# New homes for two loads, eight weight groups left to the next stage, and every sixth gate and up tile as one float32 product

**Profile.** How to read it: one execution, slowest core, us unless ns; L and a number is a source line. 1 busy time by engine, 2 the same in 40 slices (tenths; PEclk the granted TensorE clock), 3 DMA queues, 4 the chain that set the end, 5 groups by cost and what they waited for, 6 DMA issues and landing times.

```text
span 464.7 us, 9758 instructions; the slowest of 8 cores (456.7 to 464.7 us)
## 1 busy us (share of the span) xinstructions
PE 375.9 (81%) x3832; PEld 327.3 (70%) x3832; DVE 335.0 (72%) x509; ACT 265.7 (57%) x793; POOL 193.9 (42%) x199
## 2 busy tenths in 40 slices
PE   3939798568779947998989989989988994349996
PEld 2918787566558747897979888879978883337565
DVE  2787717576986689989889777667787775353895
ACT  1526633445467403866786887877877771253471
POOL 0453002176767422296395555546533100400552
PEclk9867889788888989999999999999999998576999
DMA  7999960223999999999999999999999879990001
GB/s 194 329 340 307 347 239 1 76 92 23 77 84 85 85 87 156 117 87 87 86 89 86 87 89 92 144 83 85 89 87 87 78 242 305 337 305 0 2 0 45
DMA packets 20577, 60.80 MB, mean 131 GB/s; under 512 B 5538, under 2 KB 6050, under 8 KB 20020
## 3 DMA queue, kind: packets, MB, share of 16 engines
q0 software_dynamic: 5760, 20.97, 53.6%
q1 hardware_dynamic: 11394, 37.08, 24.3%
q10 hardware_dynamic: 3378, 2.14, 1.9%
HBM read 122.57 MB, written 0.52 MB: 265 GB/s over the span
## 4 chain that ended last, share of the span: by engine, by line
PE 31%; DVE 14%; ACT 8%; DMA 7%; issue 2%; POOL 2%; DVEq 0%; ACTq 0%; POOLq 0%
PE g_bank L1725 10%; PE g_bank L1726 9%; DMA early<-in_f_router 7%; DVE g_bank L1502 5%; ACT g_bank L1633 4%; ACT g_E L1667 2%; PE g_bank L1780 2%; DVE WL L299 1%; PE f_bank L319 1%; PE g_bank L1798 1%; DVE g_low_INV L1484 1%; PE f_bank L321 1%; PE f_bank L320 1%; PE g_bank L1744 1%; PE g_bank L1791 1%
## 5 line engine op out<-in xcount | busy, mean ns | idle before, releaser
L1633 ACT ACTIVATE g_bank<-g_bank,tables_ST 128x128 f32<-128x128 f32 x292 | 80.4, 361 | 31.5 <-PE g_bank L1726 31.0
L299 POOL TENSOR_TENSOR WL<-ring,WH 128x512 fp32r<-128x512 f32 x49 | 66.7, 1373 | 75.7 <-ACT WH L290 75.5
L1725 PE MATMUL g_bank<-g_low_XH,ring 128*128 128x128 f16 x768 | 91.9, 219 | 7.1 <-DVE g_bank L1502 2.8
L1726 PE MATMUL g_bank<-g_low_XL,ring 128*128 128x128 f16 x768 | 91.7, 219 | 0.0
L1502 DVE TENSOR_TENSOR g_bank<-g_bank,tables_ST 128x512 f32<-128x512 f32 x117 | 76.4, 692 | 18.3 <-PE g_bank L1726 17.4
L290 ACT ACTIVATE WH<-ring 128x512 fp32r<-128x512 f32 x105 | 62.6, 627 | 42.0 <-PEq L173 14.8
L1725 PEld LDWEIGHTS g_bank<-g_low_XH,ring 128*128 128x128 fp8e4 x768 | 74.4, 98 | 11.8 <-DVE g_bank L1502 4.8
L299 DVE TENSOR_TENSOR WL<-ring,WH 128x512 fp32r<-128x512 f32 x56 | 59.7, 1098 | 23.9 <-ACT WH L290 23.7
L1726 PEld LDWEIGHTS g_bank<-g_low_XL,ring 128*128 128x128 fp8e4 x768 | 75.1, 98 | 1.1 <-issue 1.0
L1725 PE MATMUL g_bank<-g_CH,ring 128*128 128x128 f16 x512 | 62.9, 219 | 6.1 <-ACT g_bank L1633 4.6
L1502 DVE TENSOR_TENSOR g_bank<-g_bank,tables_STO 128x512 f32<-128x512 f32 x79 | 52.9, 694 | 19.4 <-PE g_bank L1726 18.9
(11 more groups left out here) (348 smaller groups left out, 790.7 us busy)
## 6 DMA issues: line engine op xcount, KB each, us to landing
ring<-in_g_stream POOLq DMA_DIRECT2D x40, 512.0 KB, 88.3
ring<-in_m_stream SPq DMA_DIRECT2D x26, 512.0 KB, 19.3
ring<-in_f_stream SPq DMA_DIRECT2D x24, 512.0 KB, 18.5
ring<-in_a_stream SPq DMA_DIRECT2D x8, 512.0 KB, 15.8
residual<-in_x SPq DMA_DIRECT2D x4, 256.0 KB, 6.9
early<-in_a_read SPq DMA_DIRECT2D x1, 1024.0 KB, 10.7
early<-in_m_read SPq DMA_DIRECT2D x1, 1024.0 KB, 4.9
early<-in_g_scale_rows SPq DMA_DIRECT2D x1, 1024.0 KB, 14.3
```

The costliest lines, as they stand in the source:

```text
L299: eng.tensor_tensor(self.WL[n % PART_SLOTS][:, :], self.tile(name, t), f32(self.WH[n % PART_SLOTS][:, :]), ALU.subtract).then_inc(self.lo_ ...
L1633: last = act.activation(dst[:, j, :], src[:, j, :], ACT.Copy, scale=ratio(c, k)[:, j:j + 1])
L1725: pe.matmul(bank[:, cols], codes[:, cols], high[:, k, :], start=k == 0 and j == 0, stop=False, skip_group_check=True)
L1726: mm = pe.matmul(bank[:, cols], codes[:, cols], low_part[:, k, :], start=False, stop=True, skip_group_check=True)
```

**Starting point.**

| | us |
|---|---|
| time, median of 3 runs | 469.62 (467.05 to 472.86) |
| time of the profiled execution | 466.48 |
| its span, slowest core (0) | 464.7 |
| spans of the 8 cores | 456.7 to 464.7 |
| PE / DVE / ACT / POOL busy | 375.9 / 335.0 / 265.7 / 193.9 |

**Task.**

```python
x = x + xattn(layernorm(x), pos, ctx)      # read, 16-head attention, write; then the second layer:
    gate = einsum('bli,oi->blo', g_in, mlp_in_w[0])    # 512 -> 2048; mlp_in_w is ctx_1024
    up   = einsum('bli,oi->blo', u_in, mlp_in_w[1])
    mlp_out = silu(gate) * up                          # then write: 2048 -> 512 and side outputs
x = x + gqa(layernorm(x))                  # third: 32 heads of 128, 8 kv heads, 4-bit codes
    w = (qw - 8) * repeat(scales, 128, axis=0)         # for q, k, v and o
    softmax(causal(rope(q) @ rope(k).T / sqrt(128))) @ v, then @ w_o
x = x + ffn(layernorm(x))                  # last: top 2 of 16 experts of rank 64
    base = x @ base_w.T + base_b;  hidden = x @ A.T;  logits = x @ router_w.T
    out = base + 0.5 * einsum(combine(top2(softmax(logits))), hidden, B)
```

**Change tried.** Every sixth tile of the gate and up products (4, 10, 16, 22, 28 of 32) is direct: neither copied nor subtracted, multiplied once as float32 with the unsplit activations. Fourteen loads of codes are issued in stage m, one every three tiles, where it was 24 with one every two tiles; the other ten follow at the start of g. The output scale rows go over the g stage's input parts XH and XL, after the last projection tile, and are split later. The router's matrix gets a packed tensor at the place of "early" and is loaded where the output scale rows were. Of the f groups, the last eight are issued in f and no longer in g.

```diff
--- before.py
+++ after.py
@@ -85,6 +85,8 @@
 PART_CODES = CODE_TILES // CODE_LOADS * NT
 CODE_SLOTS = G_TILES // CODE_TILES
 TABLES = 5 * 16
+F_LEFT = 8
+CODES_IN_M = 14
 
 
 def gqa_tables(arena):
@@ -190,6 +192,7 @@
 
         self.low_of, self.freed, self.first_group, self.first_float, self.is_codes = [], [], {}, {}, []
         codes, lows = 0, {False: 0, True: 0}
+        self.directs = [0]
         for name, (dram, tiles, is_codes) in streams.items():
             self.first_group[name], self.first_float[name] = len(self.freed), len(self.low_of)
             for g in range(tiles // (CODE_TILES if is_codes else GROUP)):
@@ -199,6 +202,7 @@
                     self.freed.append([(self.codes_used, codes)])
                 else:
                     for t in range(g * GROUP, (g + 1) * GROUP):
+                        self.directs.append(self.directs[-1] + self.direct(name, t))
                         if self.direct(name, t):
                             self.low_of.append((self.used, len(self.low_of) + 1))
                             continue
@@ -210,6 +214,8 @@
 
     def direct(self, name, t):
 
+        if name == "m":
+            return t < 8 * M_BLOCKS and t % 6 == 4
         if name != "f" or t >= F_BLOCKS * KD:
             return False
         return t % 2 == 1 if ROUTING[0] <= t < ROUTING[1] else t % 3 == 2 and t > 3
@@ -233,12 +239,12 @@
             for sem, count in self.freed[q - RING]:
                 eng.wait_ge(sem, count)
 
-    def load(self, eng, name):
+    def load(self, eng, name, left=0):
 
         names = list(self.streams)
         at = names.index(name) + 1
         end = self.first_group[names[at]] if at < len(names) else len(self.freed)
-        until = min(end + RING, len(self.freed))
+        until = min(end + RING, len(self.freed)) - left
         for q in range(self.issued, until):
             if self.is_codes[q]:
                 continue
@@ -295,7 +301,7 @@
         if self.direct(name, t) or by_pool != (eng.engine == mybir.EngineType.Pool):
             return
         n = self.first_float[name] + t
-        eng.wait_ge(self.hi_done, n + 1 - sum(self.direct(name, x) for x in range(t)))
+        eng.wait_ge(self.hi_done, n + 1 - self.directs[n])
         eng.tensor_tensor(self.WL[n % PART_SLOTS][:, :], self.tile(name, t), f32(self.WH[n % PART_SLOTS][:, :]),
                           ALU.subtract).then_inc(self.lo_done[by_pool], 1)
 
@@ -1001,14 +1007,12 @@
             codes = 0
             for n in range(4, M_TILES):
                 st.low(pool, "m", n)
-                if 2 * codes + 5 <= n - 6:
+                if codes < CODES_IN_M and 3 * codes + 5 <= n - 6:
                     st.load_codes(pool, codes)
                     codes += 1
                 if JOIN_AT <= n < JOIN_AT + C * JOIN_EVERY and (n - JOIN_AT) % JOIN_EVERY == 0:
                     cols = slice((n - JOIN_AT) // JOIN_EVERY * FEAT, ((n - JOIN_AT) // JOIN_EVERY + 1) * FEAT)
                     pool.tensor_tensor(R[:, cols], R[:, cols], H[:, cols], ALU.add).then_inc(joined, 1)
-            for j in range(codes, RING):
-                st.load_codes(pool, j)
             pool.wait_ge(joined, C)
             write.pool(pool)
 
@@ -1136,8 +1140,11 @@
                     elif n >= 2:
                         pe.wait_ge((silu_done, unit_done)[o], n - 1)
                     for k in range(4):
-                        st.product(pe, "m", 8 * n + 4 * o + k, YH[:, 4 * o + k, :], YL[:, 4 * o + k, :], bank,
-                                        k == 0, k == 3)
+                        if st.direct("m", 8 * n + 4 * o + k):
+                            st.direct_product(pe, "m", 8 * n + 4 * o + k, F[o][:, k * P:(k + 1) * P], bank, k == 0, k == 3)
+                        else:
+                            st.product(pe, "m", 8 * n + 4 * o + k, YH[:, 4 * o + k, :], YL[:, 4 * o + k, :], bank,
+                                       k == 0, k == 3)
                         if n and o == 0 and k == 3:
                             turn_unit(n - 1)
 
@@ -1190,14 +1197,14 @@
         ROWS_EARLY = EARLY_BYTES // (4 * P)
         SN = [ar.shared("SN0", env["early"], EARLY_BYTES), ar.sb("SN1", [P, N_QKV * 2 - ROWS_EARLY, P])]
         SNR = [ar.over(f"SN{n}", f"SNR{n}", [P, SN[n].shape[1], P], F32R) for n in range(2)]
-        SNO = ar.over("SN0", "SNO", [P, O_CHAINS, NT])
-        SNOR = ar.over("SN0", "SNOR", [P, O_CHAINS, NT], F32R)
         high_rows = ar.sb("high_rows", [P, 8, P], F32R)
         xn = env["H"]
         norm = Norm(s, ar, R, xn, env["row_stats"])
         low = Arena(nc, "g_low_", env["parts_at"], env["after_parts"])
         XH = low.sb("XH", [P, KD, P], F16)
         XL = low.sb("XL", [P, KD, P], F16)
+        SNO = low.over("XH", "SNO", [P, O_CHAINS, NT])
+        SNOR = low.over("XH", "SNOR", [P, O_CHAINS, NT], F32R)
         ST, STO, rt, mask, sel = env["tables"]
         INV = low.sb("INV", [P, N_QKV, KD, 4])
         INVO = low.sb("INVO", [P, 4 * O_CHAINS, NH])
@@ -1371,7 +1378,7 @@
         SPLIT_ROWS = (9, 44, 56)
         AT_SCORES = (118, 148, 166, 184, 202, 222, 242, 262)
         SCORES, MAX, EXP, INVERT, NORMALISE, TURN, COPY, VALUES, HIGH, LOW = 0, 1, 4, 8, 10, 18, 20, 23, 25, 28
-        LOAD_O_ROWS = ENDED[7] + 12
+        LOAD_O_ROWS, ROUTER = ENDED[N_QKV - 1] + 3, ENDED[7] + 12
 
         def step(i, k):
 
@@ -1379,9 +1386,8 @@
 
         SUM = [step(i + 1, 14) for i in range(NKV - 1)] + [step(NKV - 1, 32)]
         SUM_ADD = [at + 3 for at in SUM]
-        SPLIT_O = [step(i, 14) for i in range(3, NKV)] + [step(NKV - 1, 20)]
+        SPLIT_O = [step(NKV - 1, at) for at in (-4, 0, 4, 14, 18, 22)]
         SUMS_SCALED, ZERO_O = SUM_ADD[-1] + 2, SUM_ADD[-1] + 8
-        ROUTER = ZERO_O + 10
 
         bc = lambda ap: ap.unsqueeze(1).broadcast_to([ap.shape[0], REP, P])
         flat = lambda ap: ap.rearrange("p a n -> p (a n)")
@@ -1390,7 +1396,7 @@
         def _(sp):
             sp.dma_start(SN[0][:, :, :], t["g_scale_rows"][:, 0:ROWS_EARLY, :]).then_inc(rows_loaded, 16)
             sp.dma_start(SN[1][:, :, :], t["g_scale_rows"][:, ROWS_EARLY:, :]).then_inc(rows_loaded, 16)
-            st.load(sp, "g")
+            st.load(sp, "g", F_LEFT)
 
         @block.gpsimd
         def _(pool):
@@ -1462,6 +1468,8 @@
             ratios(0, slice(0, FIRST_SETS))
             pool.tensor_copy(ident16[:, :], ident[:, :]).then_inc(mask_set, 1)
             pool.tensor_copy(mask16[:, :], mask[:, :]).then_inc(mask_set, 1)
+            for j in range(CODES_IN_M, RING):
+                st.load_codes(pool, j)
             items = [(CODE_TILES * (j - RING + 1), lambda j=j: st.load_codes(pool, j)) for j in range(RING, CODE_SLOTS)]
             items += [(SPLIT_ROWS[n], lambda n=n: split_rows(n)) for n in range(3)]
             items += [(SPLIT_O[m], lambda m=m: split_step(3 + m // 3, m % 3)) for m in range(6)]
@@ -1638,12 +1646,12 @@
                 act.activation(XS_high[:, :], score_bank[:, 0:P], ACT.Copy).then_inc(xs_high, 1)
 
             def load_o_rows():
+                act.wait_ge(st.codes_used, last_tile(N_QKV - 1) + 1)
+                act.dma_start(SNO[:, :, :], t["g_scale_rows_o"]).then_inc(o_rows_loaded, 16)
+
+            def load_router():
                 act.wait_ge(zero_done, ropes_until(2 * ROWS_EARLY // 4 - 1))
-                act.dma_start(SNO[:, :, :], t["g_scale_rows_o"]).then_inc(o_rows_loaded, 16)
-
-            def load_router():
-                act.wait_ge(zero_o_done, O_CHAINS)
-                act.dma_start(env["early"][:, :, 0:AR], t["f_router"]).then_inc(env["router_loaded"], 16)
+                act.dma_start(env["router"][:, :, :], t["f_router"]).then_inc(env["router_loaded"], 16)
 
             def copy_raw(c):
                 act.wait_ge(zero_done, ropes_until(c))
@@ -1853,7 +1861,7 @@
         s = Stage(nc, ctx, "f_")
         banks = s.banks
         ar = Arena(nc, "f_", env["after_parts"], env["end"])
-        A = ar.shared("A", env["early"], EARLY_BYTES)[:, :, 0:AR]
+        A = ar.shared("A", env["router"], EARLY_BYTES)
         xn = env["H"]
         norm = Norm(s, ar, R, xn, env["row_stats"], taken=True)
         XH = ar.sb("XH", [P, KD, P], F32R)
@@ -2098,7 +2106,8 @@
         weights.place_parts(arena)
 
         early = nc.alloc_sbuf_tensor_at("early", [P, KD, P], F32, offset=arena.next)
-        env = {"early": early, "row_stats": row_stats, "router_loaded": nc.alloc_semaphore(name="router_loaded"),
+        router = nc.alloc_sbuf_tensor_at("router", [P, KD, AR], F32, offset=arena.next)
+        env = {"early": early, "router": router, "row_stats": row_stats, "router_loaded": nc.alloc_semaphore(name="router_loaded"),
                "m_read_loaded": nc.alloc_semaphore(name="m_read_loaded"), "R": R, "H": H, "ident": ident, "weights": weights, "out_stored": nc.alloc_semaphore(name="out_stored"),
                "tables_loaded": nc.alloc_semaphore(name="tables_loaded"), "tables_at": (end - TABLE_BYTES) // 32 * 32,
```

(6 more changed lines are left out.)

**After the run.** Faster: a run takes 5.2% less time than it did.

The changed kernel takes 446.0 us (median of 4 runs, 443.9 to 446.9) and the kernel before, beside it, 470.8 us (467.1 to 472.9): a ratio of 0.948 with a 95% interval of 0.940 to 0.955, 24.8 us less. The forecast was 451.5 with a range of 443 to 460. The profiled executions differ less, 464.7 against 443.6 us of span.

The account below looks back on a forecast made before the run. It blamed waits on the sync engine's weight issuing, the late router and the second layer's unit products. Passage 8.5, router 5, clock 2 and second layer 2.5 make about 18 us off 469.6: 451.5 us, range 443 to 460.

Parts of the forecast that it names:

- The passage: Third stage to last: the sync engine still issues last-stage weights; with eight groups left for later, 8.5 us gained.
- The eight groups left come in time: Last stage: the eight groups are first needed by tile 32, some 30 us on, and arrive in time.
- The router: Last stage: its matrix lands 32.61 us after issue and the first side product waits; loading it early gains about 5 us.
- Loaded early, it leaves only copy and subtraction: Router's matrix before the first side product: early loading leaves only these two operations, gaining about 5 us.
- The clock: Slices from 395 to 430 us: granted clock 0.5 to 0.7 around idle times; half the dip gone gives 2 us.
- The second layer: Five splits less and fewer GpSimd descriptor jobs give back about 4 us, of which 2 to 3 us net.
- As the code stream keeps the DMA engines full up to 371 us, not all of it reaches the end: Second layer: of about 4 us given back, only 2 to 3 us net reach the end.
- the wait for the vector engine: Second layer: TensorE waits 8.4 us for unit products; fewer splits and descriptor jobs should give back about 4 us.
- A plain product: Second layer: each of five plain products costs TensorE some 0.3 us more, judged by those of the last stage.
- The spacing of the codes: Second layer: fewer descriptor jobs on GpSimd, with five splits less, should give back about 4 us together.
- The way to no gain: Output scale rows take 32.61 us, their splits hold GpSimd 15 us or more; time near 468 us; within 2%: chance 0.06.

**Why the prediction was right, and where it was wrong.**

**The main cause, shown.** The last stage was held back by two things that both stood in the stream of its own weights: SyncE, which could not reach the barrier before it had issued all 24 groups, and the router's matrix, written in 320-byte pieces, which landed 31 to 33 us after its issue. With both put back in the changed kernel it took 460.7 us, with only the router's late load in small pieces put back 461.2, with only the issuing of all 24 groups put back 459.2, and with neither 446.0. So about 14.7 us of the gain come from the two together, and either alone gives 1.5 us or nothing (the kernel before took 466.4 us beside the first of these runs and 467.2 beside the next two, so that a difference of 1 us between them means little).

The remaining 5.7 us (466.4 for the kernel before, less 460.7) come from the other moves, and they reach the end by a detour. With both put back, the second and third stages were 3.0 and 1.3 us shorter than in the kernel before, yet the last stage began at 398.9 us in both (medians), when SyncE was through its list. But the router was issued 3.6 us sooner and landed 3.1 us sooner, so that the side product followed the start of the stage by 11.2 us and not 15.3, and what came behind took 44.3 us and not 47.2.

**The passage: right.** The prediction took 8.5 us for the wait at the barrier between the third stage and the last. Over the eight cores the passage fell from 10.5 to 1.7 us, by 8.8. With all 24 groups issued in the third stage again it rose to 15.8 us, and on every core the last stage began 1.1 us after SyncE's last issue.

**The eight groups left come in time: right.** In the last stage of the changed kernel no engine of any core waits for a load, where the router alone had 7.0% of the chain that ended last.

**The router: right in size, incomplete in cause.** About 5 us were expected; the stretch to the first side product fell from 15.3 to 10.6 us, by 4.7. But the step "Loaded early, it leaves only copy and subtraction" credits the earlier load, and that was not needed: issued at its old, late place but written in one piece of 5,120 bytes to a partition, the matrix landed in 8.6 to 11.7 us and the kernel took 446.1 us. Written there with the old pitch, 2,048 pieces of 320 bytes, it landed in 31.3 to 33.0 us. Whether the early load in small pieces would have done it too, no run shows. The packets say where the time went: the pieces themselves took 3.1 us of each DMA engine (2.6 us packed), and between 2,048 pieces some 2,080 rows of weights of 4,096 bytes went through. An estimate fits this: spread over 16 DMA engines, 2,048 pieces are 128 for each; 31.5 us / 128 is 0.25 us for a piece, and at the 315 GB/s that core 0 moved before, between 389 and 402 us, a row of weights takes an engine 4,096 / (315 / 16) = 208 ns. So each small piece passed at about the rate at which one row of weights passes. The Trainium skill, "DMA: Bandwidth & Descriptors", section "Queues, rings and completion order", says that each engine takes turns between its queue rows, a packet at a time; the trace agrees, with about one row of weights to each piece. Its section "Specifications" also names 512 bytes as the smallest piece at line rate; as the pieces' own transfers took 3.1 us against 2.6, a lower rate of small pieces has next to no part in the 20 us.

**The clock: right, slightly small.** Half of the dip was to be worth 2 us. From the first side product to the end the median fell from 47.2 to 44.2 us, 3.0 less, and the granted clock of 416 to 430 us went from 0.66 to 1.00 on core 0. With the router late and in small pieces the side product waited 12 us more than with the packed matrix loaded as late; the clock was at 0.50 to 0.57 between 402 and 416 us, and the same work took 47.2 us.

**The terms are not independent: missed.** The sum listed 8.5 and 5 us as if each could be had by itself. It came out because the change did both, and in that it was lucky: with the router's load left as it was, the 8.5 us of the passage would have been worth nothing (461.2 us, against 460.7 with neither mended). The two waits ended with the same stream, so the first hid most of the second.

**The second layer: right in direction, too small, and wrong in mechanism.** Two steps failed. The first is "As the code stream keeps the DMA engines full up to 371 us, not all of it reaches the end". It takes a full transfer engine for a bound. But with the plain products taken back (all tiles split), m took 3.7 us more and g no less, and the time rose by 2.4 us; the codes shifted with m, between whose tiles they are issued: the last landed at 374.2 us against 371.9 (medians). And on the two cores whose granted clock was 0.92 over g, g took 6.8 us longer than at 1.00, which a stage bound by its loads would not do. Only while SyncE still issued all 24 groups did time saved before the last stage fail to bring its start forward. The second failed step is the wait for the vector engine, from which 4 us were to come back: it only fell from 8.4 to 7.5 us on core 0. Its first part even grew, from 3.7 to 4.7 us. VectorE did get less to do: over the gate and up products it was busy for 29.8 us before and 25.9 after. But the stretch shortened by more than the wait: from 39.0 us at a granted clock of 0.81 to 33.9 us at 0.90 on core 0, and from 36.9 to 33.8 us in the median of the cores. How much of this is clock and how much is order was not separated. On cores 2 and 3 its first part did not occur, and the stretch took 30.9 us, at a clock of only 0.81; so the wait is worth about 3 us, if nothing else made these cores differ. A plain product costs TensorE less than assumed: a plain tile and the split one behind it took 1.56 us (103.45 to 105.01 on core 0), and a split tile alone 0.69, so that the plain one costs 0.87, 0.18 us more and not 0.3.

**The third stage: a gain that the sum did not have.** It fell from 215.3 to 213.7 us. In the kernel before, TensorE waits 1.47 to 1.48 us for VectorE once on every core; on core 0 (TensorE, VectorE, GpSimd):

```profile
339.81 0.23 PE L1725 MATMUL g_bank<-g_CH,ring 128*128 128x128 f16 x1 [1.48 <-DVE g_bank L1502]
...
336.99 2.16 DVE L1564 TENSOR_SCALAR g_nmax<-g_nmax 128x4 f32<-128x4 f32 x1
...
336.78 2.35 POOL L1425 TENSOR_TENSOR g_SNOR<-g_SNO,g_high_rows 128x1024 fp32r<-128x1024 f32 x1
```

VectorE's small instruction takes 2.16 us, where it takes 0.17 for most other heads, and ends when GpSimd's split step of the output scale rows ends. The change moved the split steps; in the changed kernel the same instruction takes 0.17 us at that head and the wait is gone on every core, also with both large waits put back. So by the trace 1.5 of the 1.6 us come from the new place of the split steps; no run took this move back by itself.

**The spacing of the codes: left out of the sum.** It was named only as fewer jobs of GpSimd. With the loads of codes issued as before, and nothing else taken back, the kernel took 449.2 us, about 3 us more, of which m and g show 1.2 and 1.3. This, the 2.4 us of the plain products and the 1.5 us of the split steps are together somewhat more than the 5.7 us that the two large waits do not cover. The first two were measured with those waits mended, so how the 5.7 us divide is not shown.

**The way to no gain: did not happen.** The output scale rows, loaded behind the last projection tile, were to take as long as the router and to hold GpSimd for 15 us or more. On core 3 they landed within 15 us of their issue at 325.3, GpSimd waited 0.42 us for them, and their six steps ended at 358.8, 12.6 us ahead of their first use at 371.4.

Together the stages show 3.3 + 1.6 + 8.8 + 4.7 + 3.0 = 21.4 us against the 18 predicted. The two profiled executions differ by 21.1 us (466.48 and 445.40); the rest of the measured 24.8 lies in the slower runs of the kernel before on that occasion.

**What to carry to other kernels.**

An engine that only issues loads still has to reach the barrier, and here its pace fell along the list: on core 0 of the kernel before, SyncE put out the first seventeen groups in 14.6 us and the last seven in 13.09. Leave the loads that are needed late to the next stage. Before a late load is moved, look at the size of its pieces: the late load in one piece to a partition took 446.1 us, as much as the one issued over 90 us earlier. When two waits end with the same stream, mending one shows nothing, so that a null result for one mend does not clear its cause.

**What the runs showed of the hardware that was not expected.**

A subtraction of 128 x 512 on VectorE takes 0.68 us alone but up to 5.68 us here. Two answers of the timeline of the changed kernel, core 0 (VectorE, then GpSimd; start, us, instruction):

```profile
106.18 5.68 DVE L305 TENSOR_TENSOR WL<-ring,WH 128x512 fp32r<-128x512 f32 x1
```

```profile
105.65 0.79 POOL L265 DMA_DIRECT2D ring<-in_g_stream  x1
106.46 1.32 POOL L1015 TENSOR_TENSOR residual<-residual,hidden 128x512 f32<-128x512 f32 x1
107.71 1.29 POOL L305 TENSOR_TENSOR WL<-ring,WH 128x512 fp32r<-128x512 f32 x1
108.93 0.59 POOL L265 DMA_DIRECT2D ring<-in_g_stream  x1
109.54 1.27 POOL L305 TENSOR_TENSOR WL<-ring,WH 128x512 fp32r<-128x512 f32 x1
110.75 0.58 POOL L265 DMA_DIRECT2D ring<-in_g_stream  x1
111.35 1.62 POOL L1015 TENSOR_TENSOR residual<-residual,hidden 128x512 f32<-128x512 f32 x1
```

GpSimd has no gap as long as VectorE's one instruction lasts. The unit product stands behind it in VectorE's order, and TensorE waits 4.7 us for that. With the codes issued as before, the longest one of core 0 took 5.50 us from 122.54, and ended at 128.04, where GpSimd paused at 128.00 after 10.5 us without a gap. In the kernel before, the longest took 4.34 to 4.36 us on the eight cores; in the changed kernel 5.67 to 5.80 us on six and 3.37 on the other two, so that fewer loads of codes did not shorten it. The Trainium skill, "SBUF — State Buffer", section "SBUF: two separate sides", calls the port pair that the two engines share an exclusive lock, held for a whole instruction. The rows agree in that a VectorE instruction stretches while GpSimd works. It ends amid GpSimd's work in the first case and at a pause in the second; that VectorE loses several turns in a row is a reading of these rows, and no run tested it.
